# A two-layer graph network on 32 graphs: x1 of graphs 6 to 25 transposed by way of DRAM and VectorE, the second layer one graph later

### Which function is being tuned?

```python
# layer 1: attention over adj, three hops
Xw = x @ Wv + bv
e = leaky_relu(sj[None, :] + si[:, None] + ab, 0.2)      # sj, si = Xw @ halves of aw
alpha = adj * exp(e)
T = alpha / (alpha.sum(-1) + 1e-12)
H = x @ Wk[0] + (T @ x) @ Wk[1] + (T @ T @ x) @ Wk[2] + bk.sum(0)
x1 = layernorm(x + relu(H))
# layer 2
agg = (adj @ x1) / max(adj.sum(-1), 1e-6)
out = layernorm(x1 + relu(concat([x1, agg]) @ W.T))
```

### What does the change do?

The x1 of graphs 6 to 25 is stored to DRAM by a DMA that ScalarE issues, loaded back as 32x32 tiles by four DMAs of SyncE, and transposed by VectorE into a new buffer `x1t`. The TensorE transposes of these graphs are gone. From iteration 8 on, the second layer is done for graph k-3 instead of k-2, so `at` has five slots instead of four; iteration 8 has no second-layer product and the end of the pipeline does two. On VectorE `x1t_lo` now stands behind the edge weights. For graphs 6 to 23 the second sum is made in two halves that also leave row sums, and two ScalarE activations (`Square` with an accumulator) replace VectorE's batch-norm statistics; GpSimd makes the deviation from them.

```diff
-    TAIL = GRAPHS - 3
+    TAIL = GRAPHS - 4
+    DEEP = BY_DMA + 1                              # 8
+    TILED, TILED_END = DEEP - 2, GRAPHS - 6
+    SQUARES, SQUARES_END = TILED, GRAPHS - 8
+    def later(k, since, behind):
+        if k < since:
+            return k - behind
+        return k - behind - 1 if k > since else -1
...
+            def load_x1_tiles(c):                  # SyncE
+                if tiled(c):
+                    sp.wait_ge(s_x1[c % 2], x1_landed(c))
+                    if tiled(c - 2):
+                        sp.wait_ge(v_x1tiles, done_x1_tiles(c - 2))
+                    for t in range(TRANSFERS):
+                        sp.dma_start(x1s[t * TILE:(t + 1) * TILE, c % 2], x1_tiles[c % 2, t]).then_inc(s_x1s[c % 2], 16)
...
+            def store_x1(c):                       # ScalarE
+                if tiled(c):
+                    act.wait_ge(a_x1, done(c))
+                    if tiled(c - 2):
+                        act.wait_ge(s_x1s[c % 2], x1_landed(c - 2, TRANSFERS))
+                    act.dma_start(x1_out[c % 2], x1[:, c % 4]).then_inc(s_x1[c % 2], 16)
+            def second_squares(c):
+                if by_squares(c):
+                    act.wait_ge(v_y2, done(c))
+                    for b in range(NB):
+                        nc.scalar.activation(squares[:, b], y2[:, b], ACT.Square, bias=sum2[:, b:b + 1], scale=-float(D),
+                                             accum_out=squares2[:, b:b + 1]).then_inc(a_squares, 1)
+            def deep_iteration(k):                 # ScalarE
+                exponentials(k)
+                high_x1(later(k, DEEP, 2))
+                high_at(later(k, DEEP, 1))
+                high_e(k)
+                copy_xw(k)
+                second_squares(later(k, DEEP + 1, 3))
+                high_g(later(k, DEEP, 2), 0)
+                high_g(later(k, DEEP, 2), 1)
+                score_sums(k + 2)
+                high_u(k + 2)
+                normalise_first(k - 1)
+                store_x1(k - 1)
+                high_xt(k + 3)
+                high_v(k)
...
+            def transpose_x1(c):                   # VectorE
+                if tiled(c):
+                    dve.wait_ge(s_x1s[c % 2], x1_landed(c, TRANSFERS))
+                    nc.vector.transpose(x1t[:].rearrange("p d n -> p (d n)"),
+                                        x1s[:, c % 2].rearrange("p d q b -> p (d q b)")).then_inc(v_x1tiles, 1)
+            def deep_iteration(k):                 # VectorE
+                degree_inverse(later(k, DEEP + 1, 3))
+                aggregate(later(k, DEEP + 1, 3))
+                transpose_x1(later(k, DEEP, 2))
+                second_sum(later(k, DEEP + 1, 3))
+                edge_weights(k)
+                low_x1(later(k, DEEP, 2))
+                second_statistics(later(k, DEEP + 1, 3))
+                hops(k - 1)
+                first_sum(k - 1)
+                first_statistics(k - 1)
+                low_g(later(k, DEEP, 2), 0)
+                transpose_adj(k + 2)
+                low_g(later(k, DEEP, 2), 1)
+                low_u(k + 2)
+                row_inverse(k)
+                inner_hop(k)
+                transpose_x(k + 4)
...
+            def deep_iteration(k):                 # TensorE
+                vh_product(k)
+                ev_product(k - 1)
+                go_product(later(k, DEEP, 2), 0)
+                go_product(later(k, DEEP, 2), 1)
+                u_product(k + 2)
+                eu_product(k)
+                ag_product(later(k, DEEP, 2))
+                if k > DEEP and not tiled(k - 1):
+                    transpose_x1(k - 1)
```

More of the change, by code:

```diff
@@ L21, in build, with tiled @@
     STEADY = 3
-    TAIL = GRAPHS - 3
+    TAIL = GRAPHS - 4
     SWITCH = STEADY + 2
     BY_DMA = SWITCH + 2
+    DEEP = BY_DMA + 1
+    TILED, TILED_END = DEEP - 2, GRAPHS - 6
+    SQUARES, SQUARES_END = TILED, GRAPHS - 8
     x_rows = x_in.rearrange("g (b p) d -> g p b d", p=P)
     out_rows = out.rearrange("g (b p) d -> g p b d", p=P)
+    x1_rows = nc.dram_tensor("x1_rows", [2, N, D], f32).ap()
     x_tiles = x_in.rearrange("g (q a) (d c b) -> g c a d q b", a=TILE, b=TILE, c=P // TILE)
     adj_tiles = adj_in.rearrange("g (q a) (d c b) -> g c a d q b", a=TILE, b=TILE, c=P // TILE)
+    x1_tiles = x1_rows.rearrange("g (q a) (d c b) -> g c a d q b", a=TILE, b=TILE, c=P // TILE)
+    x1_out = x1_rows.rearrange("g (b p) d -> g p b d", p=P)
     def here(c):
         return 0 <= c < GRAPHS
+    def tiled(c):
+        return TILED <= c < TILED_END
+    def later(k, since, behind):
+        if k < since:
+            return k - behind
+        return k - behind - 1 if k > since else -1
     def done(c):
@@ L50, in si_landed, with by_squares, done_squares, done_mv2 @@
         return 16 * ((c - BY_DMA) // 2 + 1)
+    def by_squares(c):
+        return SQUARES <= c < SQUARES_END
+    def done_squares(c):
+        return NB * (c - SQUARES + 1)
+    def done_mv2(c):
+        return (c + 1) if c < SQUARES else (SQUARES + c - SQUARES_END + 1)
+    def x1_landed(c, transfers=1):
+        return 16 * transfers * ((c - TILED) // 2 + 1)
+    def done_x1_tiles(c):
+        return (c - TILED + 1)
+    def done_x1t(c):
+        return (c + 1) if c < TILED else (TILED + c - TILED_END + 1)
     def done_tiled(c):
@@ L67, in build @@
         xt = sb("xt", [P, 3, DB, N])
-        at = sb("at", [P, 4, NB, N])
+        at = sb("at", [P, 5, NB, N])
         xt_hi, xt_lo = sb("xt_hi", [P, 3, DB, N], f32r), sb("xt_lo", [P, 3, DB, N], f32r)
@@ L82, in build @@
         x1t_hi, x1t_lo = sb("x1t_hi", [P, DB, N], f32r), sb("x1t_lo", [P, DB, N], f32r)
+        x1s = sb("x1s", [P, 2, DB, N // TILE, TILE])
+        x1t = sb("x1t", [P, DB, N])
+        sum2, squares2, squares = sb("sum2", [P, NB]), sb("squares2", [P, NB]), sb("squares", [P, NB, D])
+        minus_share = sb("minus_share", [P, NB])
         xwx = sb("xwx", [P, 2, NB, D])
@@ L133, in build @@
         s_adj = [sem(f"s_adj{i}") for i in range(2)]
+        s_x1 = [sem(f"s_x1{i}") for i in range(2)]
+        s_x1s = [sem(f"s_x1s{i}") for i in range(2)]
         s_res = [sem(f"s_res{i}") for i in range(2)]
@@ L161, in build @@
         g_ln1, g_res = sem("g_ln1"), sem("g_res")
+        v_x1tiles, a_squares = sem("v_x1tiles"), sem("a_squares")
         v_atlo, a_xwx, g_rstd, v_res, s_last = sem("v_atlo"), sem("a_xwx"), sem("g_rstd"), sem("v_res"), sem("s_last")
@@ L212, in iteration @@
                     load_x_tiles(k + 5)
+                load_x_tiles(k + 6)
+            def deep_iteration(k):
+                load_x1_tiles(k - 2)
+                if k > DEEP:
+                    spread_si(k + 1)
+                load_x(k + 1)
+                load_adj_tiles(k + 4)
+                store_si(k + 2)
+                store(later(k, DEEP + 1, 3))
                 load_x_tiles(k + 6)
@@ L238, in _ @@
             load_adj_tiles(6)
-            for k in range(STEADY, LAST):
+            for k in range(STEADY, DEEP):
                 iteration(k)
+            for k in range(DEEP, LAST):
+                deep_iteration(k)
+            store(LAST - 4)
             store(LAST - 3)
@@ L256, in _ @@
             nc.gpsimd.memset(minus_one[:], -1.0).then_inc(g_half, 1)
+            nc.gpsimd.memset(minus_share[:], -1.0 / D).then_inc(g_half, 1)
             nc.gpsimd.memset(ln_eps[:], LN_EPS).then_inc(g_half, 1)
@@ L265, in _ @@
             nc.gpsimd.memset(g_lo[:, :, D:D + ONES].bitcast(f32), 0.0).then_inc(g_ones, 1)
-            gp.wait_ge(g_half, 3)
+            gp.wait_ge(g_half, 4)
             def low(dst, src, hi, finished):
@@ L278, in deviation, with deviation_of_squares @@
                 return nc.gpsimd.tensor_tensor(ln_shift[:, layer], ln_shift[:, layer], ln_rstd[:, layer], ALU.mult)
+            def deviation_of_squares():
+                nc.gpsimd.tensor_tensor(ln_shift[:, 1], sum2[:], minus_share[:], ALU.mult)
+                nc.gpsimd.tensor_scalar(ln_var[:, 1], squares2[:], 1.0 / D ** 3, LN_EPS, ALU.mult, ALU.add)
+                gp.drain()
+                nc.gpsimd.tensor_tensor(ln_rstd[:, 1], ln_var[:, 1], minus_half[:], ALU.pow)
+                gp.drain()
+                nc.gpsimd.tensor_tensor(ln_shift[:, 1], ln_shift[:, 1], ln_rstd[:, 1], ALU.mult)
             def inverse_deviation_last():
@@ L293, in low_at @@
                     gp.wait_ge(a_at, done(c))
-                    low(at_lo[:, c % 2], at[:, c % 4], at_hi[:, c % 2], g_at)
+                    low(at_lo[:, c % 2], at[:, c % 5], at_hi[:, c % 2], g_at)
             def low_e(c):
@@ L319, in normalise_second @@
                 if here(c):
-                    gp.wait_ge(v_mv2, done(c))
                     if here(c - 2):
                         gp.wait_ge(s_res[c % 2], landed(c - 2))
-                    deviation(1, mv2)
+                    if by_squares(c):
+                        gp.wait_ge(a_squares, done_squares(c))
+                        deviation_of_squares()
+                    else:
```

(169 more changed lines are left out.)

### What did one profiled run look like?

How to read it: one execution, slowest core, us unless ns; L and a number is a source line. 1 busy time by engine, 2 the same in 40 slices (tenths; PEclk the granted TensorE clock), 3 DMA queues, 4 the chain that set the end, 5 groups by cost and what they waited for, 6 DMA issues and landing times.

```text
span 408.2 us, 8082 instructions
## 1 busy us (share of the span) xinstructions
PE 394.6 (97%) x2479; PEld 351.9 (86%) x2479; DVE 334.7 (82%) x894; ACT 269.3 (66%) x553; POOL 305.9 (75%) x487
## 2 busy tenths in 40 slices
PE   8999999999999999999999999999999999999882
PEld 5888899888899899889999988899899889988771
DVE  4587888688888888898888888888888898887885
ACT  3667777476777666677766676777666677766541
POOL 1146687688888888888888888888888888876553
PEclk9999999999999999999999999999999999999997
DMA  7756455156554544555455555545355533331002
GB/s 186 141 87 117 86 104 110 35 109 117 91 99 102 107 87 106 112 94 115 90 111 95 95 105 118 92 96 115 73 108 108 111 85 75 64 62 30 26 27 77
DMA packets 157120, 38.44 MB, mean 94 GB/s; under 512 B 136211, under 2 KB 156820, under 8 KB 157078
## 3 DMA queue, kind: packets, MB, share of 16 engines
q1 hardware_dynamic: 156656, 37.67, 46.0%
q10 hardware_dynamic: 422, 0.27, 0.2%
HBM read 29.50 MB, written 8.41 MB: 93 GB/s over the span
## 4 chain that ended last, share of the span: by engine, by line
PE 85%; issue 4%; POOL 3%; POOLq 3%; ACT 3%; DVE 1%; DVEq 0%
PE vh_ps L930 30%; PE go_ps L930 29%; PE u_ps L930 11%; PE e_ps L930 10%; PE ta_ps L938 4%; POOLq L277 1%; POOLq L275 1%; POOL xw L310 1%; POOL res L326 1%; PE vh_ps L972 1%; PE go_ps L944 1%; ACT x L476 1%; ACT xw L419 0%; ACT z L409 0%; DVE et L698 0%
## 5 line engine op out<-in xcount | busy, mean ns | idle before, releaser
L458 ACT ACTIVATE xwx<-go_ps 128x256 f32<-128x256 f32 x60 | 23.1, 385 | 49.7 <-PE go_ps L930 49.5
L269 POOL TENSOR_TENSOR v_lo<-v,v_hi 128x512 fp32r<-128x512 f32 x30 | 38.9, 1298 | 18.5 <-ACT v_hi L386 18.4
L276 POOL TENSOR_TENSOR ln_rstd<-ln_var,minus_half 128x2 f32<-128x2 f32 x63 | 44.3, 704 | 8.9
L629 DVE BATCH_NORM_STATS2 bn<-y 128x6 f32<-128x256 f32 x126 | 47.1, 416 | 1.0
L310 POOL TENSOR_TENSOR xw<-xw,bias 128x512 f32<-128x512 f32 x32 | 41.6, 1299 | 3.6 <-ACT xw L419 3.6
L930 PE MATMUL vh_ps<-w_lo,xt_hi 128*128 128x512 f32 x128 | 43.5, 421 | 0.3 <-DVE v L777 0.3
L269 POOL TENSOR_TENSOR xt_lo<-xt,xt_hi 128x512 fp32r<-128x512 f32 x30 | 39.0, 1301 | 5.3 <-ACT xt_hi L386 5.3
L601 DVE TENSOR_TENSOR u_lo<-u_ps,u_hi 128x512 fp32r<-128x512 f32 x32 | 22.0, 687 | 25.1 <-ACT u_hi L386 25.1
L269 POOL TENSOR_TENSOR at_lo<-at,at_hi 128x512 fp32r<-128x512 f32 x31 | 40.2, 1298 | 1.8 <-ACT at_hi L386 1.8
L930 PE MATMUL vh_ps<-w_hi,xt_lo 128*128 128x512 f32 x128 | 40.2, 395 | 0.0
L930 PE MATMUL vh_ps<-w_hi,xt_hi 128*128 128x512 f32 x128 | 40.1, 394 | 0.0
(11 more groups left out here) (142 smaller groups left out, 1212.2 us busy)
## 6 DMA issues: line engine op xcount, KB each, us to landing
x<-in_x SPq DMA_DIRECT2D x32, 256.0 KB, 2.8
adjs<-in_adj SPq DMA_DIRECT2D x128, 64.0 KB, 3.2
result<-res SPq DMA_DIRECT2D x31, 256.0 KB, 3.9
xs<-in_x SPq DMA_DIRECT2D x120, 64.0 KB, 2.8
si_all<-si_rows SPq DMA_DIRECT2D x25, 128.0 KB, 4.0
wk<-in_L_gnn_Wk SPq DMA_DIRECT2D x3, 256.0 KB, 6.0
wcat<-in_L_gnn_W SPq DMA_DIRECT2D x1, 512.0 KB, 4.1
si_rows<-scores SPq DMA_DIRECT2D x25, 1.0 KB, 3.7
```

Of the source, the lines that this page charges most:

```text
L269: nc.gpsimd.tensor_tensor(dst, src, hi.bitcast(f32), ALU.subtract).then_inc(finished, 1)
L276: nc.gpsimd.tensor_tensor(ln_rstd[:, layer], ln_var[:, layer], minus_half[:], ALU.pow)
L458: nc.scalar.activation(xwx[:, c % 2, b], go_bank(c)[:, b, D:2 * D], ACT.Copy)
L629: nc.vector.bn_stats(bn[:, b], y[:, b])
```

### How long did it take before?

| | before |
|---|---|
| time, median of 3 | 409.5 us |
| profiled execution | 410.01 us, span 408.2 us |
| TensorE busy | 394.6 us (97%) |
| VectorE / ScalarE / GpSimd busy | 82% / 66% / 75% |
| granted clock of TensorE | 0.993 |
| from one graph's x1 transposes to the next (210.45 to 222.23) | 11.78 us |
| 200 to 300 us: TensorE, VectorE, ScalarE, GpSimd busy | 100.00, 85.75, 70.25, 84.54 us |
| 200 to 300 us: DMA share | 0.51 |

### What did the forecast say?

TensorE was taken to bound the kernel: 409.5 - 8 (transposes) + 3 (waits for x1t_lo) + 1 (layer slip) = 405.5 us. Range 401.5 to 411 us, 8 times in 10; faster by over 0.2% at 0.74.

### What happened to the run time?

Change in run time: +6.2%.

The changed kernel takes 434.6 us (median of 4 runs, 434.4 to 435.38) against 409.38 us before in the same runs (409.06 to 409.96): a ratio of 1.0619, 95% interval 1.0604 to 1.0633. The profiled execution's span is 432.3 us against 408.2.

A forecast was written before the change was run, and what follows sets the result against it.

The forecast's parts named there:

- TensorE sets the pace: Middle of the run: TensorE never idles, has its full clock, and one graph costs it 11.78 us.
- its transposes of x1 are worth about 0.4 us per graph, 8 us in all: TensorE: dropping the four x1 transposes frees about 0.4 us per tiled graph, 8 us over twenty if nothing else binds.
- VectorE's chain up to x1t_lo grows: VectorE before the second-layer product: longer chain makes TensorE wait 0.15 to 0.2 us per graph, giving back 3 to 4 us.
- x1t_lo still takes 0.68 us: VectorE, last piece of the grown chain: x1t_lo counted at 0.68 us, so the chain ends at 214.8.
- ScalarE holds with the squares and the store: ScalarE: about 1 us more plus a DMA issue, against over 3 us idle per graph, so it should hold.
- The strongest way to a slower time: ScalarE's store and squares delay exponentials and x1t_hi by 0.5 us or more: 412 us; slower by over 0.2% given 0.20.
- 1 us is lost where the layer slips: Iteration where the second layer slips: TensorE has about 4.3 us less, first-layer chain can't shrink as much; 1 us lost.
- the tail that takes the work back is full: End of the run: the tail taking back the slipped second-layer work should be full; no further loss counted.
- No term for the clock: TensorE's clock: taken as granted in full through the middle of the run; the sum holds no clock loss.

### Why was the prediction wrong?

**The main cause.** The changed kernel is 25 us slower (434.6 against 409.4 us), by two causes of like size.

First, in the steady stretch, VectorE's subtraction that makes the low part of the transposed x1 (`x1t_lo`) took 1.55 us instead of 0.68. Its first input moved from PSUM to SBUF, so both inputs are in SBUF, and it waits until the instruction that GpSimd is running ends: all twenty ended 0.54 or 0.55 us after that one. TensorE's product `go` waits for it in every graph, 12.4 us over 17 graphs, and a graph takes 12.51 us instead of 11.79, 12.2 us over the 17. With GpSimd's two neighbouring subtractions cut into quarters and VectorE untouched, the subtraction took 0.75 us, and 0.68 where GpSimd stood idle. With its first input in PSUM it took 0.68 us too, but the kernel stayed at 436.0 us: ScalarE now waited 23.1 us in all for a load that stood behind the loads of x1 in SyncE's queue. With both lifted, the input in PSUM and x1 loaded back by one DMA of rows instead of four of tiles, a graph took 11.65 us and the kernel 418.2 us. With the rows load alone the subtraction stayed at 1.54 us and the kernel at 435.1 us.

Second, running the second layer one graph later costs about 11 us, at the ends of the run. With the later layer and the squares but all transposes on TensorE, the kernel took 419.9 us: the steady graphs at 11.80 us, and iterations 27 to 30 at 58.7 us instead of 47.1. In the changed kernel these took 60.6 us.

Point by point:

- *TensorE sets the pace, and its transposes of x1 are worth about 0.4 us per graph, 8 us in all.* The pace was TensorE's before. The saving was mis-sized: with the other limits lifted a graph took 11.65 us instead of 11.79, a net 0.14 us, some 2.4 us over 17 graphs. About 0.25 us was saved at the transposes and 0.1 us lost again where `go` follows `x1t_lo`, both by the starts of TensorE's rows. With the transposes gone, the next product `vh` must wait for VectorE's `v`, which reads the PSUM buffer that `vh` writes: it started 0.05 us after `v` ended, and its first pair of matmuls took 0.57 us to the next, not the 0.47 of its like. The transposes had filled a wait in part.
- *VectorE's chain up to x1t_lo grows to end 5.8 us after TensorE has begun the product behind `eu`, 0.15 to 0.2 us too late for TensorE.* The order and its lengths were right: with x1t in PSUM and the rows load it ended after 5.75 us, and `go` started 0.15 us later.
- *x1t_lo still takes 0.68 us.* This is the step that failed. The duration was carried over from a row whose first input was in PSUM. With both in SBUF it took 1.55 us beside a busy GpSimd, the chain ended 6.63 us after that start instead of 5.8, and `go` waited 0.76 us by its row. The Trainium skill states the rule on the page "SBUF — State Buffer", section "Who interferes with whom": a VectorE instruction with two SBUF inputs contends with a GpSimd instruction that reads SBUF. Its section "SBUF: two separate sides" adds that whichever starts first keeps the shared ports for its whole instruction, and the other is blocked. The trace agrees: the subtraction ended 0.55 us after GpSimd's running one did, and GpSimd's next took 1.74 us instead of 1.30.
- *ScalarE holds with the squares and the store.* It did; in the steady stretch of the changed kernel no product of TensorE waits for it. The strongest way to a slower time named ScalarE and a late x1t_lo at 412 us: x1t_lo was late, but by VectorE's own instruction.
- *1 us is lost where the layer slips, and the tail that takes the work back is full.* This failed too. The iteration without a second layer gave back 2.0 us of the 4.3 us of products it lacks, with a 2.10 us wait for `v`. The tail was not full of TensorE's work: iterations 27 to 30 took 13.5 us more, for about 4.3 us of products moved there. TensorE stood idle 7.2 us in them instead of 0.4, the longest times 1.42 us for x1t_lo, 1.05 for g_lo and 2.61 for x1; about 1.5 us more, by an estimate from the starts of the matmuls, is the lower clock after the last of these. As far as the trace shows, the first layer's work on VectorE and GpSimd stands behind that of two second layers; no run tried another order for the tail.
- *No term for the clock, which before the change is granted in full through the middle of the run.* In the steady stretch it still is. After each of the two longest waits (2.10 and 2.61 us) the granted clock fell from its upper level, 2.4 GHz, to the lower, 1.2 GHz, and came back some microseconds later; behind the first of them the twelve matmuls of `vh` took 4.45 us instead of 2.85. A wait is not enough to say that it will fall: with all transposes on TensorE a wait of 2.37 us at the same place left it at 1.00.

The clock over the first of these in the changed kernel (columns: stretch, length, busy us and count of TensorE, its weight loads, VectorE, ScalarE, GpSimd; then the granted clock, the DMA share and GB/s):

```profile
113.00:115.00 2.00, 1.44 (x4) 1.15 (x5) 1.72 (x4) 1.49 (x4) 1.54 (x5) 0.77 0.84 191
115.00:116.00 1.00, 1.00 (x4) 0.78 (x3) 0.00 (x0) 1.00 (x4) 0.87 (x2) 0.50 1.01 282
115.00:118.00 3.00, 3.00 (x9) 2.35 (x8) 0.95 (x2) 2.97 (x8) 2.87 (x3) 0.59 0.93 231
118.00:121.00 3.00, 3.00 (x20) 2.72 (x19) 1.85 (x4) 1.52 (x3) 3.00 (x3) 1.00 0.76 79
```

### What carries over to other kernels?

When an input of a VectorE instruction moves from PSUM to SBUF, don't carry its duration over: look at what GpSimd runs at that moment. If the instruction then has two SBUF inputs and feeds the busiest engine, its price is about what is left of the GpSimd instruction that runs when it starts (0.9 us here, and nothing where GpSimd was idle). A pipeline made one stage deeper for a gain per iteration must first earn back its ends, here 11 us against a gain of 0.14 us per graph. And a queue that issues every load in order is a limit of its own that shows only when the one in front of it is lifted.

### What did the runs show of the hardware that was not expected?

- VectorE's subtraction with two SBUF inputs ended 0.54 or 0.55 us after GpSimd's running one in all twenty graphs, whether 0.27 or 1.08 us of that was left, and GpSimd's next one ended about 1.15 us after VectorE's: each waited for the other.
- Four GpSimd subtractions of 128 columns took 0.47 (`at_lo`) to 0.55 us (`xt_lo`) each on average, 1.7 to 2.2 us together, where one of 512 took 1.30: shorter instructions let VectorE in sooner and cost GpSimd time.
- Four issues of 64 KB tile loads by SyncE took 2.61 us, 0.65 each. The loads of x1, which follow four others directly in a queue that never pauses, took 2.8 to 5.8 us for the same four.
- VectorE's 32x32 block transpose took 0.72 us into PSUM and 0.70 into SBUF, beside a busy GpSimd: with one SBUF input it was not held up in any of these rows.
